# Zero-padded step weights and bias, multiplied over all 128 rows (attention block and mixture of experts, 8 cores)

## The chip, the cores and the metric

The kernel runs on one Trainium2 chip, the same program on all 8 cores, each with its own part of the batch. The metric is the device time in microseconds of the slowest core, as a median over executions. Lower is better.

## The reference

Two layers, each with a residual. The first is a state-space layer over a context of 256 positions whose output is gated by the layer norm of `x`; the second is a mixture of 8 experts (top 2 of a softmax) plus a shared expert. The part that the change touches is the step size `delta`:

```python
u = silu(xc + conv_b[None, :, None])
x_dbl = einsum('ke,bel->bkl', x_proj_w, u)
dt_lo = x_dbl[:, :DR]                      # DR = 8
delta = softplus(einsum('er,brl->bel', dt_proj_w, dt_lo) + dt_proj_b[None, :, None])
...
state = state * exp(delta * A) + (delta * u) * B_t ; y_t = state . C_t
...
y = (y + D * u) * silu(z)                  # z = layernorm(x)
x = x + y ; x = x + ffn(layernorm(x))
```

## The kernel before

Each core computes 128 positions of one batch row over a window of up to 256 positions, with 256 channels in two halves of 128 (`KH`), and then the nine feed-forward experts for its 128 positions. All five engines have a program of their own, written by hand, and they meet through semaphores. Nothing reorders the work: an engine's instructions run in the order in which they stand in its block.

**Start.** SyncE issues the input DMAs in one queue: the first part of `par` (context, input weights, conv taps), then `dtw`, the second part of `par`, `xo`, `xz`, two whole weight matrices and one raw one; then it waits for `c_rows_done`. `dtw` holds three things side by side in 8 rows (`DR`) of 768 columns: the step weights `dt_proj_w` transposed (`T_DT`), the first 8 rows of `x_proj_w` (`T_X`), and the bias (`T_BIAS`), which stands in row 0 with zeros below it. VectorE sets `filler` (128x512, bf16), and GpSimd sets `eps`, `ones_row` and the first column of each `decay` buffer.

**TensorE's order in the first 16 us.** `keep_warm(10)` multiplies `filler` by itself ten times, with results that nobody reads (L313 and L314, recorded under the helper's line L311). Then come the input projection (L319, waits for `par_in`), the map (L323: `x_proj_w` rows times step weights, so that the step size follows from `u` in one product), the bias (L329: a row of ones times the bias row, into the PSUM tiles that the step sums later accumulate in), and `keep_warm(2)` and `keep_warm(1)` between the conv taps (recorded under L311). The map is a product over 8 rows, the bias one over 1 row; every other product of the program runs over 128 rows. After them come the step sums (L346, they wait for `u_done`, `map_done`, `b_cols_done`), the C rows (L358), the transposes of `u` (L339) and of `delta` (L370), and the drives (L385), the first long stretch of matmuls.

**Beside it.** ScalarE scales the projection (L572), copies the map into `step_map` (L575), takes the exponential of `a_log` (L577, waits for `par2_in`), and then two `tanh` (L580) with a sum over `xo_sb` (L583, waits for `xo_in`) between them. VectorE adds the conv taps (L783) and forms `u2` (L788). GpSimd, once `par2_in` has come, makes `step_map`'s B columns (L695), `diag_d` (L698) and later the B diagonals `diag_b` (L722).

Of the kernel before, what the change touches and what calls it, by code (L numbers as in the profile page):

```python
# [12 lines left out]
P = 128  # L13
# [9 lines left out]
DR = 8  # L23
# [78 lines left out]
T_DT, T_X, T_BIAS, T_END = range(0, 4 * H, H)  # L102

def build(nc, xz, xo, params, dt_w, weights, c_wire, out):
    with ExitStack() as stack:
        def sb(name, shape, dt=F32):
            return stack.enter_context(nc.sbuf_tensor(name, shape, dt))

        def sem(name):  # L110
            return stack.enter_context(nc.semaphore(name))

        par = sb("par", [P, C_END])
        dtw = sb("dtw", [DR, T_END])
        xz_sb = sb("xz_sb", [P, KH, H])
        xo_sb = sb("xo_sb", [P, H])
        w_raw = [sb(f"w_raw{i}", [P, MAT]) for i in range(RAW)]
# [15 lines left out]

        filler = sb("filler", [P, I], BF16)
        eps = sb("eps", [P, 1])
        ones_row = sb("ones_row", [1, P])
        a_neg = sb("a_neg", [P, KH * NS])
        d_half = sb("d_half", [P, KH])
        diag_d = sb("diag_d", [P, KH, P])  # L140
# [74 lines left out]
        ps_step = [ps_step_b[:, :, 0:P], bank[7][:, 0:BLOCKS * P].rearrange("p (b c) -> p b c", b=BLOCKS)]  # L215
# [14 lines left out]
        par_in, par2_in, dtw_in = sem("par_in"), sem("par2_in"), sem("dtw_in")  # L230
# [5 lines left out]
        whole_in = [sem(f"whole_in{m}") for m in (GATE, UP)]  # L236
        out_stored = sem("out_stored")

        filler_set, eps_set, ones_set, zeros_set = sem("filler_set"), sem("eps_set"), sem("ones_set"), sem("zeros_set")
        b_cols_done, map_made, map_done = sem("b_cols_done"), sem("map_made"), sem("map_done")  # L240
        a_exp_done, a_neg_done = sem("a_exp_done"), sem("a_neg_done")
        d_half_done, diag_d_done = sem("d_half_done"), sem("diag_d_done")
# [32 lines left out]
        @block.sync  # L275
        def _(sp):
            sp.dma_start(par[:, 0:C_FIRST], params[:, 0:C_FIRST]).then_inc(par_in, 16)
            sp.dma_start(dtw[:, :], dt_w).then_inc(dtw_in, 16)
            sp.dma_start(par[:, C_FIRST:], params[:, C_FIRST:]).then_inc(par2_in, 16)
            sp.dma_start(xo_sb[:, :], xo).then_inc(xo_in, 16)  # L280
            sp.dma_start(xz_sb[:, :, :], xz.rearrange("(k p) h -> p k h", p=P)).then_inc(xz_in, 16)
            for at, n in enumerate(FETCH):
                i, m = ORDER[n]
                if at == FIRST_MATS:
                    sp.wait_ge(c_rows_done, 1)
                    sp.dma_start(c_wire, c_rows[:, :]).then_inc(c_sent, 16)
                    sp.wait_ge(c_sent, 16)
                    for g in range(GROUPS):
                        some = slice(g * NG, (g + 1) * NG)
                        sp.dma_start(c_all[:, some, :], c_wire[some, :].unsqueeze(0).to_broadcast([P, NG, OWN])).then_inc(c_in[g], 16)  # L290
                if n in WHOLE:
                    sp.dma_start(w_whole[m][:, :], weights[EXPERTS[i], m]).then_inc(whole_in[m], 16)
                    continue
                if n in PLAIN:
                    sp.wait_ge(drive_done, len(UNITS))
                    sp.dma_start(w_down[PLAIN[n]], weights[EXPERTS[i], m]).then_inc(down_in[PLAIN[n]], 16)
                    continue
                j = TURN[n]
                if j >= RAW:
                    sp.wait_ge(w_lo_done, j - RAW + 1)  # L300
                sp.dma_start(w_raw[j % RAW][:, :], weights[EXPERTS[i], m]).then_inc(w_in[j % RAW], 16)
            sp.wait_ge(result_done, 1)
            sp.dma_start(out, result[:, :]).then_inc(out_stored, 16)
            sp.wait_ge(out_stored, 16)

        @block.tensor
        def _(pe):
# [18 lines left out]
            pe.wait_ge(ones_set, 1)  # L326
            for k in range(KH):
                for b in range(BLOCKS):
                    nc.tensor.matmul(ps_step[k][:, b, :], ones_row[:, :], dtw[0:1, T_BIAS + k * P:T_BIAS + (k + 1) * P],  # L329
                                     start=(b == 0), stop=False, skip_group_check=True)  # L330
            for k in range(KH):
                pe.wait_ge(taps_done[k], DC - 1)
# [353 lines left out]

        @block.gpsimd
        def _(pool):
            nc.gpsimd.memset(eps[:, :], EPS).then_inc(eps_set, 1)
            nc.gpsimd.memset(ones_row[:, :], 1.0).then_inc(ones_set, 1)  # L690
            for i in range(RING):
                ins = nc.gpsimd.memset(decay[i][:, :, 0:1], 0.0)
            ins.then_inc(zeros_set, 1)
            pool.wait_ge(par2_in, 16)
            nc.gpsimd.tensor_scalar(step_map[:, :, 0, P:], xp_w[:, :, NS:], 0.5, None, ALU.mult).then_inc(b_cols_done, 1)  # L695
            nc.gpsimd.tensor_scalar(d_half[:, :], d_skip, 0.5, None, ALU.mult).then_inc(d_half_done, 1)
            pool.wait_ge(d_half_done, 1)
            nc.gpsimd.tensor_tensor(diag_d[:, :, :], ident.unsqueeze(1).to_broadcast([P, KH, P]),  # L698
                                    d_half[:, :].unsqueeze(2).to_broadcast([P, KH, P]), ALU.mult).then_inc(diag_d_done, 1)
            pool.wait_ge(a_exp_done, 1)  # L700
            nc.gpsimd.tensor_scalar(a_neg[:, :], a_neg[:, :], -1.0, None, ALU.mult).then_inc(a_neg_done, 1)

            def z_root():

                y, v, c, r = rstd[:, 0:KH], neg_half_v[:, 0:KH], nr[:, 0:KH], root[:, 0:KH]
                pool.wait_ge(vneg_done, 1)
                pool.wait_ge(rstd_done, 1)
                nc.gpsimd.tensor_tensor(c, y, v, ALU.mult).then_inc(zn_link, 1)
                pool.wait_ge(zn_link, 1)  # L710
                nc.gpsimd.tensor_tensor(c, c, y, ALU.mult).then_inc(zn_link, 1)
                pool.wait_ge(zn_link, 2)
                nc.gpsimd.tensor_scalar(c, c, 1.5, None, ALU.add).then_inc(zn_link, 1)
                pool.wait_ge(zn_link, 3)
                nc.gpsimd.tensor_tensor(r, c, y, ALU.mult).then_inc(root_done, 1)
                pool.wait_ge(root_done, 1)
                nc.gpsimd.tensor_tensor(shift[:, :], neg_mean[:, :], r, ALU.mult).then_inc(shift_done, 1)

            def b_diagonals(first, some):

                for b in range(BLOCKS):
                    ins = nc.gpsimd.tensor_tensor(diag_b[:, b, first:first + some, :],  # L722
                                                  ident.unsqueeze(1).to_broadcast([P, some, P]),
                                                  b_t[:, b, first:first + some].unsqueeze(2).to_broadcast([P, some, P]), ALU.mult)
                return ins

            def split_lo(j, cols=MAT, at=0):
                nc_cols = slice(at, at + cols)
                pool.wait_ge(w_hi_done, j + 1)
                return nc.gpsimd.tensor_tensor(w_lo[j % SPLIT][:, nc_cols], w_raw[j % RAW][:, nc_cols],  # L730
                                               w_hi[j % SPLIT][:, nc_cols].bitcast(F32), ALU.subtract)

            def parts(u):
                k, g = UNITS[u]
                pool.wait_ge(c_in[g], 16)
                pool.wait_ge(scan_done, u + 1)
                if u >= 2:
                    pool.wait_ge(y_done, u - 1)
                nc.gpsimd.tensor_tensor(part[u % 2][:, :, :], state[u % RING][:, :, OWN:],  # L739
                                        c_all[:, g * NG:(g + 1) * NG, :], ALU.mult).then_inc(part_done, 1)  # L740

            def gate_of_z():

                pool.wait_ge(z_done, KH)
                pool.wait_ge(tanh_z_done, 1)
                nc.gpsimd.tensor_tensor(gate2[:, :, :], tanh_z[:, :, :], z[:, :, :], ALU.mult).then_inc(gate2_done, 1)

            pool.wait_ge(b_t_done, 1)
            b_diagonals(0, NG // 2).then_inc(half_diag_done, 1)
            b_diagonals(NG // 2, NG // 2).then_inc(diag_b_done, 1)  # L750
            for g in range(1, GROUPS):
                b_diagonals(g * NG, NG).then_inc(diag_b_done, 1)
            parts(0)
            parts(1)
            z_root()
            parts(2)
            parts(3)
            gate_of_z()
            parts(4)
            split_lo(0, MAT // 2, 0)  # L760
            parts(5)
            split_lo(0, MAT // 2, MAT // 2).then_inc(w_lo_done, 1)
            parts(6)
            for j in range(1, len(SPLITS)):
                split_lo(j).then_inc(w_lo_done, 1)
# [279 lines left out]
```

## Time and profile before

| | |
|---|---|
| median of 3 runs | 90.98 us (90.97 to 94.7) |
| the profiled execution's own time | 90.92 us |
| its span on the slowest core | 89.1 us |
| spans of the eight cores | 86.4 to 89.1 us |
| mean granted TensorE clock, by core | 0.962 to 1.000 |
| TensorE matmuls busy | 82.1 us, 92% of the span |
| VectorE, ScalarE, GpSimd busy | 56%, 67%, 79% |

### The profile page before, as it was taken

What the parts mean: (1) busy time and instruction counts of PE and PEld (TensorE: products, weight loads), DVE (VectorE), ACT (ScalarE), POOL (GpSimd) and SP (SyncE); (2) the same over time, 40 slices, a digit from 0 to 9 for tenths busy, and PEclk for the clock granted to TensorE, in tenths of its full rate; (3) what the DMA queues carried; (4) which work ended last, traced back from release to release, by engine and by line L of the source; (5) the groups of instructions that cost most, each with busy time, mean ns of one, the idle gap of its engine ahead of it and who ended that gap; (6) DMA issues with size and microseconds to landing.
All of it is one profiled execution on the core that took longest, in us unless ns stands there. A gap on an engine that the chain in (4) does not pass through costs nothing.

```text
span 89.1 us, 1279 instructions; the slowest of 8 cores (86.4 to 89.1 us)
## 1 busy us (share of the span) xinstructions
PE 82.1 (92%) x412; PEld 64.4 (72%) x413; DVE 49.8 (56%) x94; ACT 59.3 (67%) x106; POOL 70.1 (79%) x58
## 2 busy tenths in 40 slices
PE   3999799997999999999999779999999999999980
PEld 1357469876688898454588478888888798889970
DVE  2007926799999999985181891625044061706310
ACT  5007953999999969989479998848936673223200
POOL 2040009999785899999999999999999999999600
PEclk9999555899999999999999999999999999999999
DMA  1699910399999961099777469976699910000001
GB/s 13 184 194 320 313 50 4 72 245 285 338 329 283 309 224 44 18 338 318 160 204 210 173 180 390 362 248 241 169 316 305 318 72 0 0 0 0 0 0 59
DMA packets 5366, 16.23 MB, mean 182 GB/s; under 512 B 600, under 2 KB 1256, under 8 KB 5360
## 3 DMA queue, kind: packets, MB, share of 16 engines
q1 hardware_dynamic: 5360, 16.16, 59.3%
q8 instruction: 3, 0.05, 0.2%
q14 instruction: 3, 0.02, 0.1%
HBM read 16.02 MB, written 0.14 MB: 181 GB/s over the span
## 4 chain that ended last, share of the span: by engine, by line
PE 82%; DVE 8%; ACT 5%; issue 2%; ACTq 0%; DVEq 0%
PE drives L385 16%; PE drives L484 9%; PE bank L484 9%; PE drives L527 8%; PE drives L311 8%; PE drives L506 8%; PE bank L346 5%; PE bank L401 4%; PE bank L498 4%; DVE conv L783 3%; ACT w_hi L554 3%; PE drives L464 2%; PE bank L464 2%; PE drives L358 1%; DVE state L976 1%
## 5 line engine op out<-in xcount | busy, mean ns | idle before, releaser
L730 POOL TENSOR_TENSOR w_lo<-w_raw,w_hi 128x1024 fp32r<-128x1024 f32 (+1 forms) x22 | 49.6, 2295 | 0.1
L554 ACT CAST w_hi<-w_raw 128x1024 fp32r<-128x1024 f32 x21 | 21.7, 1055 | 4.1 <-DMA w_raw<-weights 3.9
L385 PE MATMUL drives<-diag_b,du_t 128*128 128x256 f32 x64 | 15.4, 386 | 0.7 <-issue 0.7
L968 DVE SCALAR_TENSOR_TENSOR decay<-decay,drives 128x512 f32<-128x512 f32 x9 | 6.2, 686 | 17.4 <-ACT decay L670 17.4
L830 DVE TENSOR_TENSOR_SCAN state<-decay,drives 128x1024 f32<-128x1024 f32 x7 | 15.7, 2283 | 0.0
L385 PEld LDWEIGHTS drives<-diag_b,du_t 128*128 128x128 f32 x64 | 11.6, 190 | 2.7 <-issue 1.3
L616 ACT ACTIVATE decay<-bank,a_neg 128x255 f32<-128x255 f32 x32 | 12.1, 486 | 0.0
L722 POOL TENSOR_TENSOR diag_b<-par,b_t 128x512 f32<-128x512 f32 (+1 forms) x10 | 8.3, 868 | 4.4 <-DVE b_t L796 4.4
L739 POOL TENSOR_TENSOR part<-state,c_all 128x512 f32<-128x512 f32 x7 | 8.9, 1270 | 1.8 <-PE bank L401 1.2
L311 PE MATMUL drives<-filler 128*128 128x512 bf16 (+1 forms) x22 | 8.1, 495 | 2.2 <-DVE filler L777 1.4
L670 ACT ACTIVATE decay<-drives,half_scale 128x512 f32<-128x512 f32 x9 | 6.2, 689 | 4.8 <-PE drives L484 4.7
L506 PE MATMUL drives<-diag_b,hid_hi 128*128 128x256 f32 x32 | 7.6, 380 | 0.0
L566 ACT ACT_TABLE_LOAD x5 | 6.4, 1283 | 0.8 <-PEq L1037 0.7
L976 DVE SCALAR_TENSOR_TENSOR state<-decay,wts,bank 128x512 f32<-128x512 f32 x9 | 6.7, 747 | 0.4
L311 PEld LDWEIGHTS drives<-filler 128*128 128x128 bf16 x23 | 2.4, 116 | 5.9 <-issue 2.2
L498 PE MATMUL bank<-par,state 128*128 128x128 f32 x36 | 5.5, 274 | 1.3 <-DVE state L976 1.3
L498 PEld LDWEIGHTS bank<-par,state 128*128 128x128 f32 x36 | 4.4, 140 | 2.7 <-DVE state L976 1.7
L506 PEld LDWEIGHTS drives<-diag_b,hid_hi 128*128 128x128 f32 x32 | 5.8, 191 | 0.6
L783 DVE SCALAR_TENSOR_TENSOR conv<-drives,par,conv 128x256 f32<-128x256 f32 x6 | 2.6, 480 | 5.8 <-ACT conv L572 5.7
L484 PE MATMUL drives<-w_hi,xc_hi 128*128 128x512 f32 x16 | 5.8, 443 | 0.0
L982 DVE TENSOR_TENSOR hid_lo<-bank,hid_hi 128x512 fp32r<-128x512 f32 x5 | 3.4, 690 | 3.8 <-ACT hid_hi L681 3.8
L484 PE MATMUL bank<-w_lo,xc_hi 128*128 128x512 f32 x16 | 5.0, 397 | 0.0
(132 smaller groups left out, 132.6 us busy)
## 6 DMA issues: line engine op xcount, KB each, us to landing
w_raw<-weights SPq DMA_DIRECT2D x21, 512.0 KB, 6.9
diag_b<-weights SPq DMA_DIRECT2D x4, 512.0 KB, 7.3
w_whole<-weights SPq DMA_DIRECT2D x2, 512.0 KB, 7.3
c_all<-c_wire SPq DMA_DIRECT2D x4, 256.0 KB, 7.1
par<-params SPq DMA_DIRECT2D x1, 262.5 KB, 3.2
xz_sb<-xz SPq DMA_DIRECT2D x1, 256.0 KB, 5.1
xo_sb<-xo SPq DMA_DIRECT2D x1, 128.0 KB, 4.6
out<-result SPq DMA_DIRECT2D x1, 128.0 KB, 1.7
```

What stands on the lines that cost most here:

```text
L311: nc.tensor.matmul(bank_of[:, 0:cols], filler[:, 0:P], filler[:, 0:cols], start=True, stop=True)
L385: mm = nc.tensor.matmul(to[:, :, b, :], du_t[:, k, b, :], diag_b[:, b, first:first + some, :], start=(b == 0), stop=True, skip_group_check ...
L484: mm = nc.tensor.matmul(out_bank, x[:, k, :], w[s][:, k * I:(k + 1) * I], start=(t == 0), stop=(t == len(todo) - 1))
L498: mm = nc.tensor.transpose(ps_hid[i % 2][:, c * P:(c + 1) * P], hid[i % 2][:, c * P:(c + 1) * P], ident)
L506: mm = nc.tensor.matmul(ps_out, hid_hi[i % 2][:, c, :].bitcast(F32), w_down[PLAIN_DOWNS.index(i)][:, c * H:(c + 1) * H], start=False, stop ...
L554: nc.scalar.copy(w_hi[j % SPLIT][:, :], w_raw[j % RAW][:, :]).then_inc(w_hi_done, 1)
L616: ins = nc.scalar.activation(decay[u % RING][:, n, 1:], ps_delta[k][:, 1:WIN], ACT.Exp, scale=a_neg[:, c:c + 1])
L722: ins = nc.gpsimd.tensor_tensor(diag_b[:, b, first:first + some, :], ident.unsqueeze(1).to_broadcast([P, some, P]), b_t[:, b, first:first ...
L730: return nc.gpsimd.tensor_tensor(w_lo[j % SPLIT][:, nc_cols], w_raw[j % RAW][:, nc_cols], w_hi[j % SPLIT][:, nc_cols].bitcast(F32), ALU.su ...
L739: nc.gpsimd.tensor_tensor(part[u % 2][:, :, :], state[u % RING][:, :, OWN:], c_all[:, g * NG:(g + 1) * NG, :], ALU.mult).then_inc(part_don ...
L830: nc.vector.tensor_tensor_scan(state[u % RING][:, :, :].rearrange("p n t -> p (n t)"), decay[u % RING][:, :, :].rearrange("p n t -> p (n t ...
L976: nc.vector.scalar_tensor_tensor(out=hid[i % 2], in0=gated[i % 2], scalar=wts[:, e:e + 1], in1=ps_up[i % 2], op0=ALU.mult, op1=ALU.mult).t ...
```

## The change

`dtw` becomes 128 rows tall. GpSimd clears the whole tile (128x768) as its first instruction, and SyncE waits for that clear before it issues the DMA of the 8 rows with data; the wait stands between the first and the second DMA of its queue. The map matmul takes all rows of `dtw`. The row of ones becomes a 128x128 tile of ones, and the bias matmul multiplies all 128 rows of it with all 128 rows of the bias columns, 127 of which are zeros. What is added up is the same.

```diff
-        dtw = sb("dtw", [DR, T_END])
+        dtw = sb("dtw", [P, T_END])
...
-        ones_row = sb("ones_row", [1, P])
+        ones = sb("ones", [P, P])
...
             sp.dma_start(par[:, 0:C_FIRST], params[:, 0:C_FIRST]).then_inc(par_in, 16)
-            sp.dma_start(dtw[:, :], dt_w).then_inc(dtw_in, 16)
+            sp.wait_ge(dtw_zeroed, 1)
+            sp.dma_start(dtw[0:DR, :], dt_w).then_inc(dtw_in, 16)
...
-                    nc.tensor.matmul(ps_step[k][:, b, :], ones_row[:, :], dtw[0:1, T_BIAS + k * P:T_BIAS + (k + 1) * P],
+                    nc.tensor.matmul(ps_step[k][:, b, :], ones[:, :], dtw[:, T_BIAS + k * P:T_BIAS + (k + 1) * P],
                                      start=(b == 0), stop=False, skip_group_check=True)
...
+            nc.gpsimd.memset(dtw[:, :], 0.0).then_inc(dtw_zeroed, 1)
             nc.gpsimd.memset(eps[:, :], EPS).then_inc(eps_set, 1)
-            nc.gpsimd.memset(ones_row[:, :], 1.0).then_inc(ones_set, 1)
+            nc.gpsimd.memset(ones[:, :], 1.0).then_inc(ones_set, 1)
```

The line of the map matmul does not change in the text (`dtw[:, ...]`), but its operands grow from 8 rows to 128.

GpSimd's instructions at the start of the program, before the change (a row gives the line, the operation, the tile and its partitions x columns):

```order
L689 MEMSET eps 128x1
L690 MEMSET ones_row 1x128
L692 MEMSET decay 128x4 x3
L695 ISA
L695 TENSOR_SCALAR step_map<-par 128x2x16
```

The same place with the change:

```order
L690 MEMSET dtw 128x768
L691 MEMSET eps 128x1
L692 MEMSET ones 128x128
L694 MEMSET decay 128x4 x3
L697 ISA
L697 TENSOR_SCALAR step_map<-par 128x2x16
```

One instruction is new and stands first, and the one for the ones has 128 rows in place of 1.

SyncE's queue at the start, before the change, as far as its wait for the C rows:

```order
1 L277 DMA par<-params 128x525
2 L278 DMA dtw<-dt_w 8x768
3 L279 DMA par<-params 128x251
4 L280 DMA xo_sb<-xo 128x256
5 L281 DMA xz_sb<-xz 128x2x256
```

With the change:

```order
1 L277 DMA par<-params 128x525
2 L279 DMA dtw<-dt_w 8x768 [waits dtw_zeroed]
3 L280 DMA par<-params 128x251
4 L281 DMA xo_sb<-xo 128x256
5 L282 DMA xz_sb<-xz 128x2x256
```

The order is the same; the second DMA, and with it all behind it, now waits for GpSimd's first instruction. On TensorE no instruction moves: the same matmuls stand in the same order with the same number of columns.

## Rows read from the trace of the kernel before

**Rows 1.** The page's row of the granted clock, slowest core, span in 40 slices.

```profile
PEclk9999555899999999999999999999999999999999
```

**Rows 2.** Spans and mean granted clock of three of the eight cores.

```profile
core 2: 89.1 us, clock 0.962
core 3: 86.4 us, clock 1.000
...
core 7: 88.7 us, clock 0.981
```

**Rows 3.** TensorE's timeline, core 2: start, duration, line, tiles, idle before.

```profile
1.44 4.45 PE L311 MATMUL drives<-filler 128*128 128x512 bf16 x10 [1.44 <-DVE filler L777]
...
5.68 1.17 PE L319 MATMUL drives<-par 128*128 128x259 f32 x4
6.78 1.13 PE L323 MATMUL drives<-dtw 8*128 8x256 f32 x4
7.75 1.05 PE L329 MATMUL bank<-dtw,ones_row 1*128 1x128 f32 x8
...
9.87 0.50 PE L311 MATMUL drives<-filler 128*128 128x384 bf16 x1 [0.41 <-DVE conv L783]
10.29 2.26 PE L346 MATMUL bank<-step_map,u 128*128 128x144 f32 x8
...
16.47 3.72 PE L385 MATMUL drives<-diag_b,du_t 128*128 128x256 f32 x16
```

**Rows 4.** Core 2 by stretch: busy by engine, granted clock, DMA share, GB/s.

```profile
5.90:9.30 3.40, 3.24 (x18) 2.31 (x17) 2.14 (x5) 2.10 (x6) 0.84 (x2) 1.00 0.88 269
9.30:14.00 4.70, 4.29 (x16) 3.04 (x16) 2.66 (x9) 3.50 (x9) 0.60 (x2) 0.51 0.44 155
14.00:16.20 2.20, 2.20 (x13) 2.20 (x12) 1.24 (x4) 0.78 (x3) 2.20 (x5) 0.50 0.02 4
```

**Rows 5.** Core 3 in one stretch, same columns.

```profile
8.30:11.70 3.40, 2.76 (x16) 1.79 (x17) 2.60 (x9) 3.13 (x7) 0.21 (x1) 1.00 0.71 243
```

**Rows 6.** TensorE's timeline, core 3.

```profile
5.29 1.04 PE L319 MATMUL drives<-par 128*128 128x259 f32 x4
...
9.77 1.25 PE L346 MATMUL bank<-step_map,u 128*128 128x144 f32 x8
...
14.01 1.99 PE L385 MATMUL drives<-diag_b,du_t 128*128 128x256 f32 x8
```

**Rows 7.** TensorE's timeline, core 7.

```profile
5.68 1.77 PE L319 MATMUL drives<-par 128*128 128x259 f32 x4
...
10.63 2.26 PE L346 MATMUL bank<-step_map,u 128*128 128x144 f32 x8
...
16.16 4.01 PE L385 MATMUL drives<-diag_b,du_t 128*128 128x256 f32 x16
```

**Rows 8.** Timeline of the first 1.5 us, core 2: GpSimd, VectorE, SyncE.

```profile
0.72 0.10 POOL L689 MEMSET eps<- 128x1 f32 x1 [0.29 <-POOLq L1037]
...
0.75 0.19 POOL L690 MEMSET ones_row<- 1x128 f32 x1
0.89 0.16 POOL L692 MEMSET decay<- 128x4 f32 x3
0.90 0.48 DVE L777 MEMSET filler<- 128x512 bf16 x1 [0.90 <-PEq L1037]
1.15 0.35 SPq L278 DMA_DIRECT2D dtw<-dt_w  x1
```

**Rows 9.** Timeline of core 3: GpSimd's first two-input product, ScalarE's uses of late inputs.

```profile
6.17 0.61 POOL L698 TENSOR_TENSOR diag_d<-par,d_half 128x256 f32<-128x256 f32 x1
...
7.92 0.22 ACT L577 ACTIVATE a_neg<-par 128x32 f32<-128x32 f32 x1
...
8.74 0.40 ACT L583 ACTIVATE result<-xo_sb 128x256 f32<-128x256 f32 x1
```

**Rows 10.** DMA issues: KB, median us from issue to landing.

```profile
xo_sb<-xo SPq DMA_DIRECT2D x1, 128.0 KB, 4.5
```

More of the change, by code:

```diff
@@ L237, in build @@
         out_stored = sem("out_stored")
-        filler_set, eps_set, ones_set, zeros_set = sem("filler_set"), sem("eps_set"), sem("ones_set"), sem("zeros_set")
+        filler_set, dtw_zeroed, eps_set, ones_set, zeros_set = sem("filler_set"), sem("dtw_zeroed"), sem("eps_set"), sem("ones_set"), sem("zeros_set")
         b_cols_done, map_made, map_done = sem("b_cols_done"), sem("map_made"), sem("map_done")
```

## The prediction

> **What bounds the kernel now.** I read the cores first, because the time is that of the slowest. The eight programs are equal, yet core 3 takes 86.4 us and core 2 takes 89.1 [rows 2]; the reader should see that the mean granted clock goes with it: 1.000 on core 3, 0.981 on core 7, 0.962 on core 2. The page's clock row shows where the loss lies: one dip, from the fifth slice to the eighth, some 9 to 18 us into the span [rows 1]. Cut into stretches, core 2 has clock 1.00 until 9.3 us and 0.50, that is 1.2 GHz, from then to about 16.2 [rows 4]. On core 7 the dip is half as long, since its mean clock lies half as far below 1.
>
> How much does a dip cost? The milestone that I use is the first drive matmul, L385. It starts at 14.01 on core 3, at 16.16 on core 7 and at 16.47 on core 2 [rows 3, 6, 7]. What is left from there to the end is 86.4 - 14.01 = 72.4 us on core 3, 88.7 - 16.16 = 72.5 on core 7 and 89.1 - 16.47 = 72.6 on core 2. So all that separates the cores has happened by then, and what is lost there is lost at the end, one for one. TensorE has 92% of the span busy, and nothing later has room to give it back.
>
> The 2.46 us between cores 2 and 3 have two parts. The first is older than the dip: the step sums L346 start at 9.77 on core 3, at 10.29 on core 2 and at 10.63 on core 7 [rows 3, 6, 7]. There the ten filler matmuls and the input projection ran at low speed for longer: the projection took 1.04 us on core 3 and 1.77 on core 7, and the ten fillers on core 2 took 4.45 us, 0.44 each, although the clock column says 1.00. The change adds no work before the projection and takes none away, so this part stays. The second part is the dip: from L346 to L385 core 3 needs 14.01 - 9.77 = 4.24 us, core 7 5.53 and core 2 6.18.
>
> **Why the clock falls.** On core 2 TensorE is busy for 3.24 of the 3.40 us ahead of the fall [rows 4], and its only gap there and just behind is 0.41 us or less [rows 3]. On core 3 it is busy for just 2.76 of the 3.40 us from 8.3 to 11.7, and the clock stays [rows 5]. So it isn't the busy share that separates them. What does: core 2's stretch is made of the map on 8 rows, 6.78 to 7.75, and the bias on 1 row, 7.75 to 8.8, some 2 us in all [rows 3]; core 3's stretch from 8.3 holds only the very end of them, and its matmuls have 128 rows. I take it that the monitor counts the rows in use, so that two microseconds of thin matmuls are nearly idle ones to it.
>
> The Trainium skill, page "TensorE: Matmul & The Clock Gate", section "Why this matters for your kernels", warns of long idle gaps between bursts of matmuls. By that rule alone a kernel whose longest gap here is 0.41 us would not lose its clock, and a change that closes no gap would gain nothing: 90.9 us. The trace doesn't bear it out as the only way to lose the clock, since core 2 lost it without such a gap.
>
> **The change, part by part.**
>
> Map and bias over 128 rows: the price is nil if a matmul's time goes by its columns. The map's four passes over 8 rows and 256 columns take 0.97 us from start to start (7.75 - 6.78), the projection's four over 128 rows and 259 columns took 1.04 on core 3 with their tail, the map's 1.13 with theirs [rows 3, 6]. Nothing gained, nothing lost; bounds -0.05 and +0.1 us.
>
> The dip: if it goes on every core, core 7 reaches L385 at 10.63 + 4.24 = 14.87 instead of 16.16 and ends at 88.7 - 1.29 = 87.4. Core 2 reaches it at 10.29 + 4.24 = 14.53 instead of 16.47 and ends at 89.1 - 1.94 = 87.2. Core 3 stays at 86.4. The slowest core is then one like core 7, at 87.4, and the gain is 89.1 - 87.4 = 1.7 us, not the 2.7 that core 3 seems to promise, because the late start of L346 remains. Its lower end is 86.4, if in an execution every core starts as early as core 3; its upper end some 0.2 more, 87.6, the spread of the 72.4 to 72.6 us above.
>
> The clear on GpSimd: no row has a memset of 128x768. The row of ones, 128 elements in one row, lets the next instruction start 0.14 us later (0.75 to 0.89), the one-column eps 0.03 later [rows 8], so some 0.11 / 127 = 0.87 ns for an element of a row: 0.67 us plus the tail, done at about 1.45. The other end is a two-input product, 0.61 us for 256 columns, 2.4 ns each [rows 9]: 1.8 us, done at 2.55. I take 1.45, since the nearer row is a memset too. The tile of ones and the rest of GpSimd's start are then done near 1.8, or near 3.2 at the other end; the bias, their first user, starts at 7.75 on core 2.
>
> The wait on SyncE: the DMA of `dtw` goes out at about 1.5 instead of 1.15, and all behind it (the rest of `par`, `xo`, `xz`, the weights) is 0.35 us later; at the other end 1.45 later. What hides it: with `xo`'s 4.5 us to landing [rows 10] for every one, `dtw` has landed by 6.0, and the map can't start before the projection is through (6.78 on core 2, about 6.3 on core 3). Each issue takes SyncE about 0.35 us [rows 8], so the rest of `par` goes out near 1.85 and `xo` near 2.25; the same 4.5 us put them down by 6.4 and 6.8, needed by ScalarE at 7.92 and 8.74 [rows 9]. At the slow end they land 1.1 later, at 7.5 and 7.9, still in time, and `dtw` at 7.1, which would move map and bias by up to 0.8 us; behind them stand the fillers between the taps, which wait for VectorE anyway, and the path through the taps doesn't pass the map. Cost 0, up to 0.3 us.
>
> The clear beside VectorE's `filler` memset: this is the one place where the clear could reach the path, because `filler` starts the fillers and on core 2 the projection starts when they end (5.68). The memset takes 0.48 us from 0.90 while GpSimd is busy until 1.05 [rows 8], which leaves open whether it waited. If it has to wait for the clear, it starts at 1.45 and the whole core is 0.55 us late, or 1.6 at the far end. I take 0. The Trainium skill, page "SBUF — State Buffer", section "Who interferes with whom", says that a VectorE instruction with at most one SBUF input, outside the two-port modes, doesn't contend with GpSimd; this memset has none. By the page the cost is 0, and the trace has no clear contact of the two to agree with.
>
> Sum: span 89.1 - 1.7 + 0 = 87.4, and with the 1.8 us around it (90.92 - 89.1) **89.2 us**, against the profiled execution's 90.92. That one lies 0.06 under the median of 90.98, so the ratio is 0.98.
>
> **The rivals.**
>
> Zeros don't count, or rows don't: the granted clock follows something that padding with zeros doesn't change, and the dips stay. For it: 120 of the 128 rows carry zeros, and no row of this trace has a matmul with zero rows. Against it: the rows rule out the busy share, and the row count is the plainest thing left. It would go the same way if only gaps of TensorE counted, since the change closes none. Time 90.9, no change.
>
> The dip is only shortened or moved: the padded 2 us keep the clock, but around 9 to 10.3 TensorE still has only three short fillers and the 0.41 us gap, and a core whose dip is as long as core 7's remains. Such a core now costs 88.7: time 90.5. Against it: core 3 ran through the same gap at 8.3 to 11.7 with clock 1.00.
>
> The filler memset waits for the clear: 0.55 us late, dips gone, 89.2 + 0.55 = 89.8. The far end gives 90.8.
>
> The clear is much slower than both rows, the side on which the kernel loses: `xo`, now down by 6.8 - 0.35 = 6.45, may come 8.74 - 6.45 = 2.3 us later before the second `tanh` moves, and everything up to L346 moves with it. For a result above 90.9 the clear has to eat that 2.3 and the 1.7 gained, so it must end about 4.0 us after 1.15, and, as it starts at 0.72, take 4.4 us, 5.7 ns for an element of a row against 0.87 and 2.4 in the rows. With 5.5 us it would give 90.9 + 1.1 = 92.0.
>
> **How the numbers follow.** Dips gone, 88.9 to 89.5: 0.70, and with the earlier starts down to 88.2: 0.03 more. Filler memset late: 0.05. Dip shortened: 0.07. No change in the clock: 0.12. Slow clear: 0.03. The predicted 89.2 is that of the first. The range 88.4 to 90.6 holds the first, the early starts for the most part, the late filler and the shortened dip, some 0.83; what is left out is the unchanged clock and the slow clear. A measurement of this kernel can tell about 2% from no change, and 2% below 90.98 is 89.16, in the middle of the likeliest case: faster by over 2% 0.40, within 2% 0.57, slower by over 2% 0.03.
>
> **What would show it.** The mean granted clock should be 1.000 on all cores, but for a drop at the very end, and the spans 86.4 to about 87.4. L323 and L329 should read 128*128 with the durations of before; L346 should start at 9.8 to 10.6 as before and L385 4.2 us after it. The clear should take 0.7 us, the DMA of `dtw` start near 1.5, and the filler matmuls at 1.44. The prediction is wrong if any core still has 0.50 between 9 and 16 us (then rows are not what counts, or not all), if the first filler starts at 2 us, or if ScalarE's L583 waits for a DMA.

## The result: 89.3 us, and the granted clock no longer falls

The changed kernel was timed at 89.03, 89.17, 89.50 and 90.27 us, a median of 89.34, against 90.97 and 90.98 before. The ratio is 0.985 (95% interval 0.981 to 0.990); a second set of executions gave 0.983 (0.977 to 0.989). In some executions, whatever the kernel, two or more cores show a mean clock of only 0.82 to 0.93 and the time is some microseconds longer; all times and ratios below leave these out. The profiled execution took 89.17 us with a span of 87.3.

The page's clock row, slowest core, to be read against [rows 1]:

```profile
PEclk9999999999999999999999999999999999999999
```

The cores' spans and mean granted clocks, against [rows 2]; all eight show 1.000:

```profile
core 0: 87.3 us, clock 1.000
...
core 3: 87.2 us, clock 1.000
...
core 7: 86.1 us, clock 1.000
```

TensorE's timeline on core 0, the slowest, against [rows 3] and [rows 7]:

```profile
1.44 4.45 PE L312 MATMUL drives<-filler 128*128 128x512 bf16 x10 [1.44 <-DVE filler L779]
5.68 1.74 PE L320 MATMUL drives<-par 128*128 128x259 f32 x4
7.25 1.03 PE L324 MATMUL drives<-dtw 128*128 128x256 f32 x4
8.12 1.05 PE L330 MATMUL bank<-dtw,ones 128*128 128x128 f32 x8
...
10.21 0.34 PE L312 MATMUL drives<-filler 128*128 128x384 bf16 x1 [0.41 <-DVE conv L785]
10.63 1.24 PE L347 MATMUL bank<-step_map,u 128*128 128x144 f32 x8
...
14.86 1.99 PE L386 MATMUL drives<-diag_b,du_t 128*128 128x256 f32 x8
```

The fillers and the projection are as slow as on core 7 before, and L347 (the L346 of the kernel before) starts at the same 10.63. From there to L386, the first drive matmul, it is 4.23 us in place of 5.53, and from L386 to the end 87.3 - 14.86 = 72.4. The same core by stretch, against [rows 4]:

```profile
5.90:9.30 3.40, 3.27 (x16) 2.66 (x16) 1.81 (x5) 1.87 (x5) 1.27 (x4) 1.00 1.05 287
9.30:14.00 4.70, 4.14 (x27) 2.92 (x27) 3.69 (x12) 4.45 (x11) 1.37 (x4) 1.00 0.41 139
```

TensorE is about as busy from 5.9 to 9.3 as core 2 was (3.27 against 3.24 us), with the gap of 0.41 us still there; only the row counts differ. What the change adds, in the timeline of the first 2 us, against [rows 8]:

```profile
0.72 0.74 POOL L690 MEMSET dtw<- 128x768 f32 x1 [0.29 <-POOLq L1039]
...
0.90 0.48 DVE L779 MEMSET filler<- 128x512 bf16 x1 [0.90 <-PEq L1039]
1.40 0.10 POOL L691 MEMSET eps<- 128x1 f32 x1
1.43 0.20 POOL L692 MEMSET ones<- 128x128 f32 x1
...
1.48 0.33 SPq L279 DMA_DIRECT2D dtw<-dt_w  x1
```

The clear holds GpSimd for 0.68 us (0.72 to 1.40), `dtw` goes out at 1.48, and VectorE's memset, which now lies wholly beside the clear, keeps its start and its 0.48 us.

### The profile page after: what moved, and what is told of

It is laid out like the page before. It is cut to its first block, busy times and chain, and to the rows that moved or that the text cites. A ratio compares the mean times of both kernels' runs of the same rounds, so it can differ in the third digit from the quotient of the medians.

```text
span 87.3 us, 1281 instructions; the slowest of 8 cores (86.1 to 87.3 us)
## 1 busy us (share of the span) xinstructions
PE 80.0 (92%) x413; PEld 62.4 (71%) x413; DVE 49.5 (57%) x94; ACT 59.6 (68%) x106; POOL 70.7 (81%) x59
## 4 chain that ended last, share of the span: by engine, by line
PE 72%; DVE 11%; ACT 7%; POOL 5%; issue 2%; ACTq 0%; DVEq 0%
PE drives L386 13%; PE bank L485 10%; PE drives L485 10%; PE drives L528 8%; PE drives L507 8%; PE drives L312 8%; POOL diag_b L724 5%; PE bank L402 4%; PE bank L499 4%; DVE conv L785 3%; ACT w_hi L555 3%; DVE state L832 3%; PE drives L465 2%; PE bank L465 2%; ACT L567 1%
## 5 line engine op out<-in xcount | busy, mean ns | idle before, releaser
L386 PE MATMUL drives<-diag_b,du_t 128*128 128x256 f32 x64 | 15.5, 386 | 0.7 <-POOL diag_b L724 0.3
L386 PEld LDWEIGHTS drives<-diag_b,du_t 128*128 128x128 f32 x64 | 11.5, 190 | 3.0 <-issue 1.3
```

The costliest lines, as they stand in the source:

```text
L386: mm = nc.tensor.matmul(to[:, :, b, :], du_t[:, k, b, :], diag_b[:, b, first:first + some, :], start=(b == 0), stop=True, skip_group_check ...
```

## Experiments

### What takes the dip away

**1. The changed kernel again.**

> The changed kernel once more, beside the kernel before, for a firm ratio and for more executions with their eight spans and clocks. If the granted clock no longer falls on any core, every execution shows 1.00 on all eight and the slowest core lies between 86.9 and 87.7 us: a time of 89.0 to 89.5 against about 91.0, ratio 0.980. If the fourth timed run of 90.27 us (one core at 88.4 us with clock 1.000) is a regular case of its own, some executions repeat it and the ratio is nearer 0.985.

Measured: 89.04, 89.15 and 89.18 us, every slowest core 87.2 or 87.3, all clocks 1.00. The 90.27 was not repeated. Eight executions of the kernel before, taken beside it, ranged from 90.02 to 90.97: in those at 90.02 and 90.36 no core had the long dip (mean clock 0.962), and the slowest span was 88.2 and 88.5 instead of about 89.1.

**2. Clear, wait and tall tile, but thin matmuls.**

```diff
-  dtw[:, T_X + ...], dtw[:, T_DT:T_DT + H]
+  dtw[0:DR, T_X + ...], dtw[0:DR, T_DT:T_DT + H]
-  ones[:, :], dtw[:, T_BIAS + ...]
+  ones[0:1, :], dtw[0:1, T_BIAS + ...]
```

> The clear, the wait of SyncE and the 128-row tile of ones stay, but the map is multiplied over 8 rows and the bias over 1 row as in the kernel before. Theory (the clock follows the rows in use): the dips come back, mean clocks of 0.96 to 0.98 on most cores, time 90.9 to 91.0, and the clear and the wait cost nothing. Rival (the gain comes from the later DMAs or from the shifted start): clocks stay at 1.00 and the time at 89.2.

Measured: 90.84 and 90.93 us. Core 0 in the list of cores and by stretch:

```profile
core 0: 89.1 us, clock 0.962
```

```profile
5.90:9.30 3.40, 3.24 (x18) 2.31 (x17) 2.14 (x5) 2.10 (x6) 1.38 (x4) 1.00 0.93 214
9.40:16.10 6.70, 6.29 (x26) 5.13 (x26) 3.73 (x12) 4.08 (x10) 2.70 (x5) 0.50 0.37 134
```

The dips are back on five cores, with the clear and the later DMAs in place. So the gain comes from the rows of the two products, and clear and wait cost nothing that shows.

**3 and 4. Only one of the two over 128 rows.** Run 3 has the map over 128 and the bias over 1, as in the diff; run 4 has the bias over 128 and the map over `dtw[0:DR, ...]`.

```diff
-  ones[:, :], dtw[:, T_BIAS + ...]
+  ones[0:1, :], dtw[0:1, T_BIAS + ...]
```

> The map over 128 rows, the bias over 1 row. Theory: about 1 us of thin matmuls is left instead of 2; cores that fell only because of both keep their clock. Expected between the two kernels: at least some cores at 1.00 that would have fallen, slowest core 87.3 to 88.7, time 89.2 to 90.5. Rival (every thin matmul counts by itself, any of them drops the clock): 90.9 as before.

> The bias over 128 rows, the map over 8 rows. Theory: as for the map alone, since both last about 1 us: time 89.2 to 90.5. If rows count in proportion (8 against 1), the two singles still differ by too little to see. Rival (only the 1-row matmuls or only the 8-row ones matter): one of the two singles is at 89.2 and the other at 90.9.

Measured: with the map alone 89.03 and 89.42 us, with the bias alone 89.02, 89.03 and 89.16; all clocks of these executions are within 0.002 of 1. Either one is enough. I had expected something between the two kernels, and the rival that one of the kinds does all the harm fell too: with either kind alone left thin, no core fell.

**5. Zeros in both operands.** The map stays on 8 rows, and the ones tile has ones in row 0 alone.

```diff
-            nc.gpsimd.memset(ones[:, :], 1.0).then_inc(ones_set, 1)
+            nc.gpsimd.memset(ones[:, :], 0.0).then_inc(ones_zeroed, 1)
+            pool.wait_ge(ones_zeroed, 1)
+            nc.gpsimd.memset(ones[0:1, :], 1.0).then_inc(ones_set, 1)
```

> As the run with only the bias over 128 rows, but the ones tile holds ones in row 0 alone and zeros below, so that 127 rows are zero in both operands; the map stays on 8 rows. Theory (rows in use count, not what stands in them): clock 1.00 on all cores, slowest 87.2 us, 89.0 to 89.2. Rival (values that change count): the dips are back, mean clocks 0.96 to 0.98, time 90.9.

Measured: 89.04 to 89.11 us in all four executions, clocks 1.00. Whether the added rows hold ones or zeros does not matter.

**6. 32 rows in place of 128**, in map and bias.

```diff
-  dtw[:, ...], ones[:, :]
+  dtw[0:32, ...], ones[0:32, :]
```

> Map and bias over 32 rows each in place of 128, zeros below row 8 and row 1 as in the changed kernel. If the rows count one by one, 2 us of quarter-height matmuls are worth half a microsecond of full ones, against 0.07 for 8 and 1 rows: cores near the edge would keep their clock, so fewer and shorter dips than with the kernel before, time 90 to 90.9. If they count in blocks of 32, nothing changes against the kernel before: 90.9. If any 32 rows were enough, 89.1.

Measured: 90.32 to 90.58 us in eight executions, ratio 1.001 (0.997 to 1.004). Core 3 in the list, two rows of its TensorE timeline, and by stretch:

```profile
core 3: 88.5 us, clock 0.981
```

```profile
7.24 1.13 PE L324 MATMUL drives<-dtw 32*128 32x256 f32 x4
8.20 1.05 PE L330 MATMUL bank<-dtw,ones 32*128 32x128 f32 x8
```

```profile
6.80:10.20 3.40, 2.95 (x16) 1.90 (x15) 2.67 (x7) 2.60 (x8) 0.29 (x1) 1.00 0.92 303
10.30:13.60 3.30, 3.30 (x13) 2.38 (x13) 1.53 (x6) 2.23 (x4) 0.00 (x0) 0.50 0.35 134
```

The long dip is gone: no core is below 0.981 in eight executions, where the kernel before has a core at 0.962 in 7 of the 12 beside it. The short one is left on one to five cores. So 32 rows count for more than 8 and 1, and for less than 128. The time is that of the kernel before in its executions without the long dip.

### What the earlier start is worth

The cores still differ by when their clock first rises. If the padded map and bias count as work, fewer fillers might do.

**7 and 8. 7 and 5 fillers at the start in place of 10.**

```diff
-            keep_warm(10)
+            keep_warm(5)
```

> The changed kernel with 7 fillers at the start in place of 10. The projection now waits for the tenth filler until 5.68 us at low speed, while its input lands at 0.72 + 3.0 = 3.7 us. Theory: three fillers of 0.43 us less put the projection at 4.4 and everything behind it 1.28 us earlier on cores that raise their clock late; as map and bias now count as full work, they warm the clock in the fillers' place: slowest core 86.0 to 86.2, time 87.8 to 88.1, ratio to before 0.97. Rival: the clock is raised later, projection, map and bias run at 1.2 GHz, or a dip comes up behind them; then 89 or more.

> The same with 5 fillers: they end at 3.57 us, just ahead of the input of the projection (3.7). Theory: 1.9 us earlier than the changed kernel on cores that raise their clock late, slowest core 85.4 to 85.8, time 87.2 to 87.6, if the xo DMA, which lands near 6.6, is in time for ScalarE, which then asks for it near 6.9. Rival: as with 7 fillers, the clock comes later or dips, 88.5 or more.

Measured: with 7 fillers 87.82 and 88.14 us, ratio 0.975 (0.963 to 0.987); with 5 fillers 87.70 and 87.78, ratio 0.972 (0.961 to 0.984). TensorE, 5 fillers, core 2 (85.9 us):

```profile
1.44 2.31 PE L312 MATMUL drives<-filler 128*128 128x512 bf16 x5 [1.44 <-DVE filler L779]
3.71 2.09 PE L320 MATMUL drives<-par 128*128 128x259 f32 x4
5.60 1.91 PE L324 MATMUL drives<-dtw 128*128 128x256 f32 x4
...
9.17 1.37 PE L347 MATMUL bank<-step_map,u 128*128 128x144 f32 x8 [0.24 <-DVE u L790]
...
13.52 1.99 PE L386 MATMUL drives<-diag_b,du_t 128*128 128x256 f32 x8
```

L320 starts 1.97 us earlier than on core 0 of the changed kernel, L386 only 1.34: the slow map delays its copy on ScalarE, and that the first `tanh`. The slowest core took 85.9 us against the 85.4 to 85.8 expected, and both times lie 0.1 to 0.2 above the expected range.

**9. The kernel before with 5 fillers.**

> The kernel before, thin map and bias and no clear, with 5 fillers in place of 10. Theory (the padded rows are what allows fewer fillers): the projection is earlier by 1.9 us, but with five fillers less ahead of 2 us of thin matmuls the clock is raised late on many cores or falls again, so that the time is no better than the changed kernel, 89 to 92. Rival (the fillers were simply too many, whatever the rows): 87.7 as in the padded kernel with 5 fillers.

Measured: 90.05 to 90.85 us in ten executions, ratio 0.997 (0.994 to 1.000). TensorE on core 2, which took 88.8 us:

```profile
3.93 2.10 PE L319 MATMUL drives<-par 128*128 128x259 f32 x4 [0.17 <-DMA par<-params]
5.95 2.07 PE L323 MATMUL drives<-dtw 8*128 8x256 f32 x4
7.82 1.91 PE L329 MATMUL bank<-dtw,ones_row 1*128 1x128 f32 x8
```

The clock column says 1.00, but map and bias each take twice as long as in [rows 3]: the clock has not risen yet. The cores that had risen fell again (mean 0.980), as core 0 by stretch:

```profile
9.60:12.30 2.70, 2.70 (x12) 1.88 (x11) 1.14 (x6) 1.91 (x5) 0.57 (x1) 0.50 0.62 235
```

Those that fell took 86.6 to 87.0 us and those that rose late 88.1 to 88.8, so it is the late rise that sets the time here. Five fillers fewer gain 1.4 us in the padded kernel (89.1 to 87.7) and 0.3% in the thin one, so it is the padding that makes them superfluous.

**10. The changed kernel with 5 fillers once more, and 11, the same with ScalarE's copy of the map behind its first `tanh`** (the loop over the two halves is written out here, and the waits are left out).

> The changed kernel with 5 fillers once more, for its ratio and beside the next one: slowest core 85.7 to 86.0, time 87.6 to 87.8.

> The same, with ScalarE's copy of the map moved behind its first tanh, and the exponential of a_log and the sum over xo behind its second. On a core that raises its clock late the map is done near 7.5, and with 5 fillers its copy (7.54 to 8.14) and the exponential hold up the first tanh until 8.16 and L347 until 9.17, where it stood 10.63 with 10 fillers. Theory: L347 moves to 8.6 to 8.8 on those cores, slowest core 85.4, time 87.2 to 87.4. Rival: the cores on which the clock is raised early, where nothing waits for the copy, or something behind L347 hold the time at 87.7.

```diff
-            nc.scalar.mul(step_map[:, :, :, 0:P], ps_map...)
-            nc.scalar.activation(a_neg[:, :], a_log, ACT.Exp)
             nc.scalar.activation(tanh_u[:, 0, :], ...)
-            nc.scalar.activation(result[:, :], xo_sb[:, :], ...)
+            nc.scalar.mul(step_map[:, :, :, 0:P], ps_map...)
             nc.scalar.activation(tanh_u[:, 1, :], ...)
+            nc.scalar.activation(a_neg[:, :], a_log, ACT.Exp)
+            nc.scalar.activation(result[:, :], xo_sb[:, :], ...)
```

Measured: run 10 87.63 to 88.47 us, ratio 0.971 (0.966 to 0.976), its slowest cores 85.8 to 86.7, wider than expected. Run 11 87.90 to 88.13, ratio 0.970 (0.966 to 0.974): no gain over run 10, where 87.2 to 87.4 was expected. L347 did move, to 8.5 to 8.9, but the load of ScalarE's next function table stands behind the exponential and the sum now, and TensorE then waits for the step sizes. ScalarE and TensorE on core 7:

```profile
9.11 1.28 ACT L567 ACT_TABLE_LOAD   x1
```

```profile
12.83 0.44 PE L371 MATMUL bank<-par,delta_t 128*128 128x128 f32 x2 [0.92 <-DVE delta_t L817]
```

**12. Exponential and sum ahead of the first `tanh`** (against run 11).

```diff
+            nc.scalar.activation(a_neg[:, :], a_log, ACT.Exp)
+            nc.scalar.activation(result[:, :], xo_sb[:, :], ...)
             nc.scalar.activation(tanh_u[:, 0, :], ...)
             nc.scalar.mul(step_map[:, :, :, 0:P], ps_map...)
             nc.scalar.activation(tanh_u[:, 1, :], ...)
-            nc.scalar.activation(a_neg[:, :], a_log, ACT.Exp)
-            nc.scalar.activation(result[:, :], xo_sb[:, :], ...)
```

> 5 fillers, and on ScalarE the exponential of a_log and the sum over xo ahead of the first tanh, where ScalarE idles for 1.05 us, then the first tanh, the copy of the map, the second tanh and at once the table load. In the run before, the load started at 9.11 instead of 9.29 only, as exponential and sum stood ahead of it. Theory (the load is what holds up the step sizes): load at about 8.6, step_abs (L588) at 9.9 to 10.1 instead of 10.4, slowest core 85.4 to 85.6, time 87.2 to 87.4. Rival: xo lands too late (near 6.6, needed then near 6.4) and delays the first tanh, or the C++ of the path lies on TensorE: 87.7 to 88.1 again.

Measured: 88.06 to 88.42 us, slower than expected by 0.7 or more. The load starts at 8.5 to 8.9, and L386 at 12.7 to 13.1, as planned. But core 1 took 86.6 us:

```profile
13.09 1.99 PE L386 MATMUL drives<-diag_b,du_t 128*128 128x256 f32 x8
```

That leaves 73.5 behind L386, not 72.4. The waits of GpSimd and of SyncE on that core:

```profile
POOL part L741 <- DMA c_all<-c_wire: 1.7, 1, 1.7
```

```profile
SPq L291 <- DMA c_wire<-c_rows: 2.4, 1, 2.4
```

### The wait behind it

`c_all` holds the C rows, which SyncE writes out to `c_wire` and reads back for all 128 rows of the tile. The same row, GpSimd waiting for `c_all`, stands in the waits of the changed kernel on core 0 with 0.6 us, and with 0.2 to 0.6 on three others; the kernel before had it on its cores 5 to 7 (0.4 to 0.7), and none on cores 0 to 4.

**13 and 14. SyncE holds back the next weights until the second of the four `c_all` DMAs has landed**, in the changed kernel and in kernel 12.

```diff
   sp.dma_start(c_all[:, some, :], ...).then_inc(c_in[g], 16)
+  sp.wait_ge(c_in[1], 16)
```

> The changed kernel, with SyncE waiting after the four c_all DMAs until the second of them has landed, before it issues more weights. Theory (the C rows compete with the weights behind them): GpSimd's wait of 0.6 us for c_all on the slowest core goes, executions with a core of 87.7 or more at clock 1.000 disappear, time 88.6 to 89.0. Rival (the wait lies beside other work, and the clock's late start is all that separates the cores): 89.0 to 89.2 as before, or more, since the weights come later.

> The last kernel (5 fillers, ScalarE's early work moved) with the same wait of SyncE. Theory: in that kernel GpSimd waits 0.6 to 1.7 us for c_all, and the core with 1.7 had its end 1.1 us late; with the C rows ahead of the weights, the slowest core is 85.3 to 85.6, time 87.1 to 87.4, against 88.1 to 88.4 without. Rival: the delay is already in the write of c_wire (2.4 us there against 1.1 in the kernel before), and stays: 87.8 to 88.3.

Measured: run 13 89.05 to 89.09 us in all five executions, ratio 0.979 (0.977 to 0.981), and no core's GpSimd waits for `c_all`. The level stays: the 0.6 us lay beside other work, as the rival said, so my 88.6 to 89.0 was wrong. No execution has a late core, but two of the seven without the edit had one (87.7 and 88.4 us) and five are too few to show that they are gone. Run 14: 87.22 to 87.42 and one execution at 88.04, against 88.06 to 88.42 in run 12; ratio **0.962** (0.957 to 0.966), the fastest kernel of this study. The execution at 88.04 still has a core at 86.2, and what makes that one late is not shown. In the profiled execution no core waits for `c_all` any more, and the cores lie within 0.4 us, 85.1 to 85.5:

```profile
core 2: 85.5 us, clock 1.000
```

**15. Also one matrix less ahead of the C rows.**

```diff
-FIRST_MATS = 3
+FIRST_MATS = 2
```

> The same, and only two weight matrices instead of three ahead of the C rows. Theory of the second part: the first weights stream until about 12 us and the C rows, now written at 11.1, stand behind them; with one matrix less the write takes 1.1 us again and the time is 0.2 to 0.5 below the run beside it. Rival: no difference.

Measured: 93.25 to 94.51 us, ratio 1.034 (1.026 to 1.041), where I had expected a small gain. The matrix held back is the first that ScalarE splits, in the middle of its decays, and ScalarE waits 4.9 us for it. ScalarE's row, TensorE's rows behind it, and the stretches, core 4 (91.4 us):

```profile
24.33 1.04 ACT L556 CAST w_hi<-w_raw 128x1024 fp32r<-128x1024 f32 x1 [4.91 <-DMA w_raw<-weights]
```

```profile
30.77 3.62 PE L387 MATMUL drives<-diag_b,du_t 128*128 128x256 f32 x8 [4.28 <-issue]
```

```profile
20.00:30.50 10.50, 6.48 (x36) 5.45 (x34) 6.10 (x3) 6.11 (x13) 5.74 (x10) 1.00 0.86 253
30.90:34.30 3.40, 3.40 (x9) 2.58 (x10) 2.29 (x1) 2.39 (x6) 2.40 (x2) 0.50 0.99 380
```

Here the clock fell behind a real gap of 4.3 us, and eight drive matmuls took 3.62 us in place of 1.99. The Trainium skill, page "TensorE: Matmul & The Clock Gate", section "Why this matters for your kernels", warns of long idle gaps between bursts of matmuls, and here the trace agrees. In the kernel before, thin matmuls did the same with no gap above 0.41 us.

## Where the forecast of 89.2 us held, and the step that failed

**Why the clock falls.** That the clock depends on "the rows in use" is shown by runs 2 to 6. Taking the rows away brings the dip back (2), padding either product is enough (3, 4), zeros in both operands do as well (5), 32 rows lie in between (6). The rival that zeros or rows don't count is out.

The prediction's own argument for it was weaker than it looked. It set core 2's stretch with the thin products against one on core 3 that begins behind them. But core 3 ran the same two products half a microsecond earlier, from 6.26 to 8.28, and a stretch around them is as busy as core 2's 3.24 us, with the clock still at 1.00 there and behind it [rows 5]:

```profile
5.40:8.80 3.40, 3.24 (x19) 2.29 (x17) 2.14 (x5) 2.12 (x6) 1.38 (x4) 1.00 0.92 274
```

So this dip needs the thin products, and they do not decide by themselves which core falls. Which cores fall, and for how long, changes from one execution to the next; what picks them stays open here. The row count was a guess that the trace allowed, and only the runs made it a finding.

**The sum.** L386 was forecast for 14.87 and came at 14.86, the slowest core for 87.4 and came at 87.3, the execution for 89.2 and came at 89.17. The late start of L346 stayed, as the forecast said. It is a cost of its own: with 5 fillers L347 starts 1.46 us earlier (9.17 against 10.63), and the slowest core takes 1.4 us less.

**The clear and the waits at the start.** 0.68 us against 0.67, `dtw` out at 1.48 against 1.5. VectorE's memset did not wait. The Trainium skill, page "SBUF — State Buffer", section "Who interferes with whom", says that a VectorE instruction with at most one SBUF input, outside the two-port modes, does not contend with GpSimd, and the trace after agrees: the memset keeps its 0.48 us beside a clear of 0.74.

**The term that was mis-sized** is the gain, "89.1 - 87.4 = 1.7 us", and with it the ratio of 0.98. It took the profiled execution, with two cores in the long dip, for the kernel before. Over its executions the slowest core before lies between 87.8 and 89.3, so the time ranges from 89.6 to 91.1, and against 89.1 to 89.2 the gain is 0.4 to 2.0 us; two sets of runs gave 1.5% and 1.7% where the forecast said 2.0%. In the second set the executions before at 90.02 and 90.36 pull it down. In the first they do not, since both there took 90.97 and 90.98: there the changed kernel was slower than forecast in two of four executions (89.50 and 90.27), which is the next step. Beside run 13, where every execution before had the long dip, the gain was 2.1%.

**The step that failed** is the premise that "what is lost there is lost at the end, one for one", that all that separates the cores has happened by L386. The executions at 89.50 and 90.27 us have a core of 87.7 and of 88.4 us at a clock of 1.000, above the 87.6 that the forecast gave as its upper end. Of the step "the wait on SyncE" I had listed only the inputs of the start as late next, and not `c_all`, which the same queue sends later. Run 12 shows a core that loses 1.1 us behind L386 while GpSimd waits 1.7 us for `c_all`, and run 14, with that wait gone, is faster by some 0.9 us in four of five executions. That the 90.27 had this cause is possible and not shown: that execution has no trace, and in the changed kernel's trace a wait of 0.6 us cost nothing.

**A small one.** Map and bias were priced at nothing, between -0.05 and +0.1 us; the map now takes 0.87 us from start to start instead of 0.97, just outside, and off the path, since L347 starts at 10.63 as on core 7 before.

## What to carry to other kernels

Read the granted clock of every core before reading the slowest one, and where it falls without a gap in TensorE's row, look at the row counts in the operands' shapes: a few thin matmuls in a row can drop the clock for the heavy ones behind them, and zeros up to 128 rows cost one memset. Then ask again which warm-up matmuls are still needed: here the padding gave 1.5 to 1.7%, and with the five fillers that it made superfluous taken out and the waits behind them put in order it came to 3.8%. Size such a gain over several executions, since the dips differ from one to the next.

## What the runs showed that I had not expected

In this kernel one thin product of about 1 us is harmless and two in a row are not: either half of the change gives the whole gain.

Where a product over 128 rows and one over fewer meet, the weight loads pause. These are the weight loads on core 1 of the run with only the bias over 128 rows; the idle time before them is 0.34 us into the 8-row map and 0.33 out of it again, and in the changed kernel neither stands. Why they pause is not shown:

```profile
6.08 0.72 PEld L324 LDWEIGHTS drives<-dtw 8*128 8x128 f32 x4 [0.34 <-issue]
7.13 0.97 PEld L330 LDWEIGHTS bank<-dtw,ones 128*128 128x128 f32 x8 [0.33 <-issue]
```

The pauses are not what drops the clock: this run has both of them, and its clocks stay at 1.00.
